# Cross-attention: halves of q and k on GpSimd, rows from two queues, maxima between first and second scores

## The edit

ScalarE now copies q and k whole from PSUM to new tiles (`cq`, `ck`), and that copy frees the bank. GpSimd writes the high half from them and then the low half. GpSimd also issues the copies of k rows for slots 0 and 1; SyncE issues those of q and of slots 2 and 3. In a step the order of TensorE is now first two scores, two maxima, other two scores. Semaphores are added for the new order, and TensorE's wait for the initialised rows at the start is gone.

```diff
--- before.py
+++ after.py
@@ -700,8 +700,10 @@
         if attend:
             place("max", 2 * s)
             place("max", 2 * s + 1)
-            if s % 26 == 25:
-                put("maxrow", s // 26)
+        if early if s < TURN else late:
+            put("scores_end", s)
+        if attend and s % 26 == 25:
+            put("maxrow", s // 26)
         if early and s == 1:
             place("maxcol", 1)
         if attend and s == 27:
@@ -772,6 +774,8 @@
         ks = [sb(f"k_rows2_{s}", [P, SLOTS, LE], F32R) for s in range(2)]
         enc = sb("enc2", [P, KT, CH])
         et = sb("enct2", [P, LE + 1])
+        cq = sb("cqt", [P, L])
+        ck = sb("ckt", [P, LE])
         kh = sb("ckt_hi", [P, LE], F32R)
         kl = sb("ckt_lo", [P, LE], F32R)
         va = [sb(f"v_cross_{s}", [P, KT, NH, CHD + 1]) for s in range(2)]
@@ -783,8 +787,8 @@
         rden = sb("rden2", [P, L])
         cx = sb("ctx2", [P, L])
         m = semaphores(nc, ctx, "w2_loaded", "va_ones", "rows_init", "acc_zero", "work_ready", "bank0_free", "bank1_free",
-                       "bank2_free", "ssq_ready", "eps_added", "rstd_ready", "xs_ready", "xt_part", "qh_ready", "q_rows_lo",
-                       "q_rows_hi", "enc_loaded", "kh_ready", "ks_ready00", "ks_ready01", "ks_ready10", "ks_ready11",
+                       "bank2_free", "ssq_ready", "eps_added", "rstd_ready", "xs_ready", "xt_part", "cq_split", "qh_ready", "ql_ready", "q_rows_lo",
+                       "q_rows_hi", "enc_loaded", "ck_split", "kh_ready", "kl_ready", "k_rows_begun", "rows_begun", "ks_ready00", "ks_ready01", "ks_ready10", "ks_ready11",
                        "nm_ready", "mh_ready", "ml_ready", "st_ready", "exp_done", "pv_done", "acc_copied", "scale_begun")
         bank_free = [m.bank0_free, m.bank1_free, m.bank2_free]
         q_rows_ready = [m.q_rows_lo, m.q_rows_hi]
@@ -824,6 +828,14 @@
 
             return next(p for w, n, p in PLAN2[kind][0] if (w, n) == (what, k))
 
+        def k_rows(eng, side, s):
+            for grp in range(4):
+                h = head_of(s, grp)
+                for blk, part in enumerate((kh, kl, kh)):
+                    r = 32 * grp + CHD * blk
+                    eng.dma_start(ks[side][r:r + CHD, s, :].bitcast(F32),
+                                  part[CHD * h:CHD * h + CHD, :].bitcast(F32)).then_inc(ks_ready[side][s // 2], DMA)
+
         block = ctx.enter_context(nc.Block())
 
         @block.sync
@@ -847,8 +859,11 @@
                 load_encoder(it.i + 1)
                 if it.kind == FIRST2:
                     sp.wait_ge(m.rows_init, 5)
-                at = slot_of(it.kind, "q", 0)
-                sp.wait_ge(bank_free[at.bank], it.uses[at.bank] + (at.use + 1))
+                if it.kind[2]:
+                    at = slot_of(it.kind, "maxcol", 1)
+                    sp.wait_ge(bank_free[at.bank], it.uses[at.bank] + (at.use + 1))
+                    sp.sem_inc(m.rows_begun, 1)
+                sp.wait_ge(m.ql_ready, it.i + 2)
                 for s in range(SLOTS):
                     for grp in range(4):
                         h = head_of(s, grp)
@@ -856,17 +871,12 @@
                             r = 32 * grp + CHD * blk
                             sp.dma_start(qr[side][r:r + CHD, s, :].bitcast(F32),
                                          part[CHD * h:CHD * h + CHD, :].bitcast(F32)).then_inc(q_rows_ready[s // 2], DMA)
-                at = slot_of(it.kind, "k", NJ - 1)
-                sp.wait_ge(bank_free[at.bank], it.uses[at.bank] + (at.use + 1))
-                for s in range(SLOTS):
-                    if s == 2 and it.kind[2]:
-                        sp.wait_ge(m.st_ready, STEPS * it.i)
-                    for grp in range(4):
-                        h = head_of(s, grp)
-                        for blk, part in enumerate((kh, kl, kh)):
-                            r = 32 * grp + CHD * blk
-                            sp.dma_start(ks[side][r:r + CHD, s, :].bitcast(F32),
-                                         part[CHD * h:CHD * h + CHD, :].bitcast(F32)).then_inc(ks_ready[side][s // 2], DMA)
+                sp.wait_ge(m.kl_ready, NJ * it.i + 2 * NJ)
+                sp.sem_inc(m.rows_begun, 1)
+                if it.kind[2]:
+                    sp.wait_ge(m.st_ready, STEPS * it.i)
+                for s in range(2, SLOTS):
+                    k_rows(sp, side, s)
 
             iterations2(sp, one)
 
@@ -882,6 +892,36 @@
                         nc.gpsimd.tensor_tensor(var[:, :], ssq[:, :], g.eps[:, :], ALU.add).then_inc(m.eps_added, 1)
                         pool.wait_ge(m.eps_added, it.i + 2)
                         nc.gpsimd.tensor_tensor(rstd[:, :], var[:, :], g.minus_half[:, :], ALU.pow).then_inc(m.rstd_ready, 1)
+                    elif what == "q_lo":
+                        f = it.i + 1
+                        at = slot_of(it.kind, "q", 0)
+                        if it.kind != FIRST2:
+                            for rows_ready in q_rows_ready:
+                                pool.wait_ge(rows_ready, HALF_ROWS * f)
+                        pool.wait_ge(bank_free[at.bank], it.uses[at.bank] + (at.use + 1))
+                        pool.sem_inc(m.cq_split, 1)
+                        nc.gpsimd.tensor_copy(qh[:, :], cq[:, :]).then_inc(m.qh_ready, 1)
+                        pool.wait_ge(m.qh_ready, f + 1)
+                        nc.gpsimd.tensor_tensor(ql[:, :], cq[:, :], qh[:, :].bitcast(F32), ALU.subtract).then_inc(m.ql_ready, 1)
+                    elif what == "k_lo":
+                        f = it.i + 1
+                        at = slot_of(it.kind, "k", k)
+                        c = slice(512 * k, 512 * k + chunk_cols(k))
+                        if k == 0 and it.kind != FIRST2:
+                            for rows_ready in ks_ready[it.parity]:
+                                pool.wait_ge(rows_ready, HALF_ROWS * it.pairs + HALF_ROWS)
+                        pool.wait_ge(bank_free[at.bank], it.uses[at.bank] + (at.use + 1))
+                        pool.sem_inc(m.ck_split, 1)
+                        nc.gpsimd.tensor_copy(kh[:, c], ck[:, c]).then_inc(m.kh_ready, 1)
+                        pool.wait_ge(m.kh_ready, NJ * f + (k + 1))
+                        nc.gpsimd.tensor_tensor(kl[:, c], ck[:, c], kh[:, c].bitcast(F32), ALU.subtract).then_inc(m.kl_ready, 1)
+                        if k == NJ - 1:
+                            if it.kind == FIRST2:
+                                pool.wait_ge(m.rows_init, 5)
+                            pool.wait_ge(m.kl_ready, NJ * f + NJ)
+                            pool.sem_inc(m.k_rows_begun, 1)
+                            for s in range(2):
+                                k_rows(pool, 1 - it.parity, s)
 
             iterations2(pool, one)
 
@@ -930,9 +970,8 @@
                     elif what == "q":
                         act.wait_ge(m.work_ready, ready)
                         if it.kind != FIRST2:
-                            for rows_ready in q_rows_ready:
-                                act.wait_ge(rows_ready, HALF_ROWS * f)
-                        nc.scalar.activation(qh[:, :], src[:, 0:L], ACT.Copy).then_inc(m.qh_ready, 1)
+                            act.wait_ge(m.ql_ready, f)
+                        nc.scalar.activation(cq[:, :], src[:, 0:L], ACT.Copy).then_inc(bank_free[at.bank], 1)
                     elif what == "t":
                         act.wait_ge(m.work_ready, ready)
                         w = chunk_cols(k)
@@ -940,10 +979,9 @@
                     elif what == "k":
                         act.wait_ge(m.work_ready, ready)
                         if k == 0 and it.kind != FIRST2:
-                            for rows_ready in ks_ready[it.parity]:
-                                act.wait_ge(rows_ready, HALF_ROWS * it.pairs + HALF_ROWS)
+                            act.wait_ge(m.kl_ready, NJ * f)
                         w = chunk_cols(k)
-                        nc.scalar.activation(kh[:, 512 * k:512 * k + w], src[:, 0:w], ACT.Copy).then_inc(m.kh_ready, 1)
+                        nc.scalar.activation(ck[:, 512 * k:512 * k + w], src[:, 0:w], ACT.Copy).then_inc(bank_free[at.bank], 1)
                     elif what == "v":
                         act.wait_ge(m.work_ready, ready)
                         if k == 0 and it.kind[2]:
@@ -966,7 +1004,6 @@
             dve.wait_ge(m.rows_init, 5)
 
             def one(it):
-                f = it.i + 1
                 for what, k, at in PLAN2[it.kind][0]:
                     if at is not None:
                         src = work[:, at.bank, :]
@@ -995,17 +1032,6 @@
                         dve.wait_ge(m.work_ready, ready)
                         nc.vector.tensor_tensor(qm[:, 2 * k:2 * k + 2, :], src.rearrange("p (s n) -> p s n", s=2),
                                                 qr[side][:, 2 * k:2 * k + 2, :].bitcast(F32), ALU.add).then_inc(bank_free[at.bank], 1)
-                    elif what == "q_lo":
```

(31 more changed lines are left out.)

## The program it belongs to

```python
# B = 8, L = 256 queries, LE = 1601 keys, NH = 16 heads, CHD = 8 per head
cq = heads(rms_norm(hidden_states, ln_post_cross_w) @ cq_w, NH, CHD)
ck, cv = split(encoder_outputs @ ckv_w, 2)
cctx = softmax(cq @ ck.T / sqrt(CHD)) @ cv          # per head
hidden_states = hidden_states + cctx @ cdense_w
```

## Baseline

| what | value |
|---|---|
| median of 3 runs | 1819.65 us (1805.59 to 1826.65) |
| the profiled execution: own time | 1817.88 us |
| its span | 1816.0 us |
| mean granted TensorE clock | 0.832 |
| PE busy | 1510.6 us (83%) |
| DVE busy | 1081.6 us (60%) |
| ACT busy | 724.9 us (40%) |
| POOL busy | 101.7 us (6%) |

### Profiler output for the unedited kernel

The page is one execution under the profiler, slowest core; times in us unless marked ns, Lnnn a source line. Parts: engine busy times, 40 slices in busy tenths (PEclk is TensorE's granted clock), DMA queues, the critical chain, the costliest instruction groups (busy, mean ns, idle before and its releaser), DMA issues. The chain is left out here.

```text
span 1816.0 us, 32843 instructions
## 1 busy us (share of the span) xinstructions
PE 1510.6 (83%) x11958; PEld 965.7 (53%) x11958; DVE 1081.6 (60%) x2025; ACT 724.9 (40%) x1180; POOL 101.7 (6%) x181
## 2 busy tenths in 40 slices
PE   2788888872289999989999999999769999777876
PEld 1677777661134343434434343444359888666655
DVE  5476666642268585756866675698054443456564
ACT  0022222212017575655756565587532221133232
POOL 1111211102000000000000000000000000000000
PEclk9799999966559696866967676699789999899898
DMA  3111211101413130403122130300120000011100
GB/s 102 35 36 37 52 44 39 38 3 34 75 25 57 25 58 10 73 8 47 34 42 40 19 64 8 54 5 2 42 91 0 0 0 0 19 36 31 48 24 18
DMA packets 63679, 62.49 MB, mean 34 GB/s; under 512 B 16597, under 2 KB 56517, under 8 KB 63557
## 3 DMA queue, kind: packets, MB, share of 16 engines
q1 hardware_dynamic: 59941, 52.45, 14.2%
q0 software_dynamic: 3616, 8.39, 1.7%
HBM read 23.30 MB, written 2.10 MB: 14 GB/s over the span
## 5 line engine op out<-in xcount | busy, mean ns | idle before, releaser
L982 DVE TENSOR_REDUCE max_parts<-work 128x1 f32<-128x512 f32 x768 | 484.3, 684 | 238.8 <-PE work L1082 237.9
L917 ACT ACTIVATE probs<-st 128x1024 f32<-128x1024 f32 (+1 forms) x416 | 423.0, 1023 | 224.1 <-PE st L1098 221.4
L1116 PE MATMUL acc<-probs,v_cross 128*9 128x256 f32 (+1 forms) x3328 | 319.2, 463 | 4.1 <-ACT acc_sb L925 3.5
L1082 PE MATMUL work<-k_rows,q_rows 24*128 24x512 f32 x768 | 264.2, 584 | 64.0 <-DMA k_rows<-ckt_hi 41.8
L1098 PEld LDWEIGHTS st<-q_max_rows,k_rows 26*128 26x128 f32 (+1 forms) x1664 | 147.9, 220 | 243.3 <-issue 181.2
L1098 PE MATMUL st<-q_max_rows,k_rows 26*128 26x256 f32 (+1 forms) x1664 | 248.7, 383 | 5.1 <-issue 5.1
L1082 PEld LDWEIGHTS work<-k_rows,q_rows 24*128 24x128 f32 x768 | 114.8, 227 | 89.9 <-issue 48.5
L1389 PE MATMUL work<-xt_hi,w_gate_up_hi 128*115 128x256 f32 (+1 forms) x384 | 108.8, 283 | 15.5 <-DVE xt_lo L1310 13.2
L1116 PEld LDWEIGHTS acc<-probs,v_cross 128*9 128x9 f32 (+1 forms) x3328 | 52.8, 91 | 119.3 <-issue 72.1
L1389 PE MATMUL work<-xt_hi,w_gate_up_lo 128*115 128x256 f32 (+1 forms) x384 | 108.8, 283 | 0.0
L1389 PE MATMUL work<-xt_lo,w_gate_up_hi 128*115 128x256 f32 (+1 forms) x384 | 108.5, 283 | 0.0
(11 more groups left out here) (236 smaller groups left out, 2427.6 us busy)
## 6 DMA issues: line engine op xcount, KB each, us to landing
k_rows<-ckt_hi SPq DMA_DIRECT2D x256, 50.0 KB
k_rows<-ckt_lo SPq DMA_DIRECT2D x128, 50.0 KB
enc<-in_ctx SPq DMA_DIRECT2D x8, 768.0 KB
memory<-in_ctx SPq DMA_DIRECT2D x8, 768.0 KB
q_rows<-qkt_hi SPq DMA_DIRECT2D x128, 32.0 KB, 2.5
k_rows<-qkt_hi POOLq DMA_DIRECT2D x64, 64.0 KB, 2.4
q_rows<-cqt_hi SPq DMA_DIRECT2D x256, 8.0 KB
k_rows<-qkt_lo POOLq DMA_DIRECT2D x32, 64.0 KB, 2.6
```

Of the source, the lines that this page charges most:

```text
L917: nc.scalar.activation(pr[0:rows, n % 4], st[0:rows, n % 2], ACT.Exp, scale=CHD ** -0.5).then_inc(m.exp_done, 1)
L982: nc.vector.reduce_max(mp[:, half, slot, grp, t, j:j + 1], src[:, :], AX_X).then_inc(bank_free[at.bank], 1)
L1082: last = nc.tensor.matmul(dst[:, :], qr[it.parity][r, 2 * half + slot, t * P:(t + 1) * P], ks[it.parity][r, 2 * half + slot, 512 * j:512 * ...
L1116: last = nc.tensor.matmul(acc[32 * i:32 * i + CHD + 1, col, :], va[side][0:rows, kt, head_of(slot, grp), :], pr[0:rows, n % 4, i, :], star ...
```

## Measured

Run time went down by 6.0%.

The changed kernel took 1708.74 us (median of 4 runs, 1703.38 to 1715.68), against 1819.59 us for the kernel before in the same comparison. The ratio is 0.9403, with a 95% interval of 0.9355 to 0.9452: 111 us less. The forecast was 1790, range 1764 to 1817: right in direction, with a gain far too small.

The account below looks back on a forecast made before the run. TensorE was taken to bound the stage, half of the steps at its lower clock level. 1820 - 13 - 20 = 1787, and a few us lost to a lower clock gave 1790 us, range 1764 to 1817.

Parts of the forecast that it names:

- TensorE waits 41.8 us at the start for rows of k; a second queue takes 13 us off: Stage start: GpSimd sends rows of the first two slots while SyncE sends q, avoiding 24 us of queueing; 13 us off.
- Pauses for the subtraction, 28.4 us, of which 20 would go: Every batch: TensorE's bank waits for VectorE's subtraction behind two maxima shrink, as ScalarE's copy frees the bank; 20 us off.
- A few us (1787 to 1790) lost because a fuller TensorE gets a lower clock: TensorE's clock: with fewer waits it gets a lower clock, which moves the sum from 1787 to 1790 us.
- The new order of scores and maxima is worth nothing: Each step: no gain, as maxima already start 0.01 us after first scores and 0.2 us before second ones.
- What could have made it slower: Exponentials late by 0.1 us in 416 steps, GpSimd slowing VectorE: 40 to 60 us, about 1840; slower by over 1%: 0.10.
- third term: The allowance of a few us lost where a fuller TensorE gets a lower clock, 1787 to 1790 us.

## Afterwards

### Why the prediction was right in direction and wrong in size

The main cause of the 111 us is the time at which a PSUM bank of q or k is declared free. Before, VectorE's subtraction freed it, standing behind two maxima in VectorE's queue; TensorE, with three banks, paused for it 29 times, mostly by about 1 us, 28.4 us in all, and TensorE's clock fell to 1.2 GHz within 3 us behind 14 such pauses. After, ScalarE's copy frees it and the pauses are gone. Early release with the old order, one queue and the subtraction on VectorE (GpSimd still casts the high halves) gave a ratio of 0.9388 (0.9243 to 0.9534), against 0.9403 (0.9355 to 0.9452) for the whole change. With the bank held in the changed kernel until GpSimd had subtracted, it took 1798 us by the median of four runs (1774 to 1821), so 65 to 89 of the 111 us were lost again. Most of the gain is clock: with the same 11958 matmuls, TensorE was busy 91.6 us less.

- **TensorE waits 41.8 us at the start for rows of k; a second queue takes 13 us off.** The queueing was there, and the maxima began 27 us earlier, but TensorE then waited 23.9 us, not 6.1, for the encoder's load, which stands at the end of SyncE's queue. Net 7.2 us. The term left out what TensorE would meet next. Nor was the second queue the main reason: with all rows sent from SyncE's queue again the two waits were 45.0 us, against 40.7 in the changed kernel and 47.9 in the one before.
- **Pauses for the subtraction, 28.4 us, of which 20 would go.** All of them went, while waits for ScalarE's copy of the accumulators grew from 3.5 to 11.0 us and those for VectorE's reciprocal from 3.7 to 6.9, which leaves 18 us. As a term of waiting it was near enough; what the pauses did to the clock was in no term.
- **A few us (1787 to 1790) lost because a fuller TensorE gets a lower clock.** This is the step that failed, and with the wrong sign. The clock rose from 0.832 to 0.891, and in place of 3 us lost, TensorE's matmuls took 91.6 us less. In five like rounds, time at the lower level fell from 267 to 38 us, which at 0.42 us for each us is 96 of 99 us. No run shows a fuller TensorE getting a lower clock: rounds in which its matmuls were busy for 77.2 of 81.1 us ran at the upper level throughout. The trace of the kernel before has the falls behind pauses; a table of the granted clock of short stretches beside the pauses of 1.0 us would have told it in advance.
- **The new order of scores and maxima is worth nothing.** Right, as far as the runs resolve it: with the old order put back the changed kernel took 1707 us (ratio 0.9355, 0.9307 to 0.9403), and the new order alone in the kernel before took 1831 (ten runs, 1788 to 1859) against 1824 us.
- **What could have made it slower: second scores held up behind the maxima, and VectorE slowed by GpSimd.** Neither was seen: putting the old order back gained nothing, and VectorE's reduction for the maxima took 684 ns in both kernels.

The Trainium skill, in "TensorE: Matmul & The Clock Gate", section "A second HAM failure mode: psum-queue depth-cycling", describes a kernel whose TensorE idles briefly between groups of matmuls as it cycles through PSUM banks, and whose clock therefore swings between the two levels. By that rule the forecast would have had the opposite sign in its third term; the trace of the kernel before agrees, with pauses of 1.00 to 1.04 us ahead of falls at 596.5, 606.7 and 617.0 us. The Trainium skill, on the same page in the section "HAM oscillation — how this bites in real kernels", tells of a kernel whose clock fell behind waits for DMA of about 3 to 5 us; here the pauses were shorter, and the measurement decides: about 1 us stood ahead of a fall.

Not settled: whether relieving VectorE is worth anything. With the subtraction back on VectorE alone the changed kernel took 1741 us (ratio 0.9534, 0.9415 to 0.9652), but with old order and one queue beside it 1716 (0.9388, 0.9243 to 0.9534); the intervals overlap. Nor is it settled which pauses bring a fall. Of the 18 falls between 590 and 1300 us in the kernel before, 4 had no such wait ahead, and some falls of the changed kernel stand beside waits of 0.4 to 0.8 us for ScalarE's copy of the accumulators. The other way round, the changed kernel waited six times for 1.0 to 1.2 us for VectorE's reciprocal (6.9 us in all), and no fall came within 3 us behind any of them. So the length of a pause alone does not tell, and why the waits for the low half of k were followed by falls so often is open.

### What to carry to other kernels

Where a profile shows TensorE at its lower clock although it is "busy", put the granted clock of short stretches beside its pauses, and price a pause by what follows it: holding a bank longer brought 17.0 us of pauses and cost 65 to 89 us. Here it paid to let the first engine that could copy a shared PSUM bank out free it, even for one more pass over the data in SBUF, and not the last of a chain whose engine has other work queued. When a wait for one transfer at the start is shortened, look at once at the next transfer in the same queue.

### What the runs showed of the hardware

- TensorE's clock fell from 2.4 to 1.2 GHz after pauses of only 1.0 us in an engine that was otherwise busy, and then stayed down for 6.8 to 27.3 us at a stretch, though the trace shows TensorE busy throughout one of the longest (27.30 of 27.30 us, from 617.0). It did not fall behind every such pause: none of the changed kernel's six waits of 1.0 to 1.2 us for VectorE's reciprocal had a fall within 3 us.
- In the kernel before, maxima that stand behind all four scores in the program are shown to start 0.01 us after the first two and 0.21 us before the last two, where their row groups differ. Here are first scores, maxima (a weight load and its matmuls) and last scores of one step:

```profile
748.12 0.39 PE L1098 MATMUL st<-q_max_rows,k_rows 26*128 26x256 f32 x2
748.13 0.18 PEld L1082 LDWEIGHTS work<-k_rows,q_rows 24*128 24x128 f32 x2
748.13 0.49 PE L1082 MATMUL work<-k_rows,q_rows 24*128 24x512 f32 x2
...
748.34 0.28 PE L1098 MATMUL st<-q_max_rows,k_rows 26*128 26x256 f32 x2
```

  The Trainium skill, in "TensorE: Matmul & The Clock Gate", section "Part 3: Packing small matmuls — row/col tiling", lets weight loads for another row group be pulled ahead of matmuls in flight. The trace agrees for the loads: that of the maxima, at 748.13, comes while the first scores (748.12 for 0.39 us) run. That the maxima's matmuls start early too is less sure, as the times of matmuls in a profile are modelled in part.
- GpSimd's cast of 128x512 took 0.61 us and its subtraction 1.27 us, against VectorE's 0.68 us for the subtraction; VectorE's reductions were not slowed by it (684 ns in both kernels).
